# Attention value products of GpSimd summed by VectorE alone, with one V block and reciprocals in PSUM

## What was changed

TensorE's sums of GpSimd's value products (`sum_values`) go away. VectorE reduces those products itself, in a `pool_reduction` ahead of each divide. So that the summed index is innermost, GpSimd makes the products in the order (q, d, k) in place of (k, q, d); then all chunks have V in one order, and the fourth weight block goes. The two divides of a group become one. The reciprocals go to PSUM, into the score columns of the group's fourth chunk, which are free by then; TensorE's sums of the third and fourth chunk therefore wait for the divide of the group two before.

```diff
-        wqkv, bqkv = sb("w_qkv", [P, 4 * E]), sb("b_qkv", [P, 4 * E])
+        wqkv, bqkv = sb("w_qkv", [P, 3 * E]), sb("b_qkv", [P, 3 * E])
...
-        parts_of = lambda c: (0, E, 2 * E) if c % CU == CU - 1 else (E, 2 * E, 0)
-        columns_of = lambda c: slice(E, 4 * E) if c % CU == CU - 1 else slice(0, 3 * E)
-        pv_pool = sb("pv_prod_pool", [P, H, H, D])
+        pv_pool = sb("pv_prod_pool", [P, H * E])
...
-        sums = sb("sums", [P, DVE_PV, E])
+        sums = sb("sums", [P, CU, E])
...
+        recip = [ps[:, 2 * g + 1, HH:HH + CU * H] for g in range(2)]
-        t_acc, o_acc = ps[:, 6, :], ps[:, 7, 0:E]
+        t_acc = ps[:, 6, :]
...
             def value_products(t, b, g):
-                need(pool, pv_summed, v)
-                pr = prob_sb[g][:, :].rearrange("p (q k) -> p k q", q=H)
-                at_v = parts_of(c)[2]
-                val = qkv[b][:, c, at_v:at_v + E].rearrange("p (k d) -> p k d", k=H)
-                nc.gpsimd.tensor_tensor(
-                    pv_pool[:, :, :, :],
-                    pr.unsqueeze(3).to_broadcast([P, H, H, D]), val.unsqueeze(2).to_broadcast([P, H, H, D]),
-                    ALU.mult).then_inc(pv_prod_ready, 1)
+                need(pool, pool_sum_v, v)
+                pr = prob_sb[g][:, :].rearrange("p (q k) -> p q k", q=H).unsqueeze(2).to_broadcast([P, H, D, H])
+                val = qkv[b][:, c, 0:E].rearrange("p (d k) -> p d k", d=D).unsqueeze(1).to_broadcast([P, H, D, H])
+                prod = pv_pool[:, :].rearrange("p (q d k) -> p q d k", q=H, d=D)
+                nc.gpsimd.tensor_tensor(prod, pr, val, ALU.mult).then_inc(pv_prod_ready, 1)
...
-                        nc.vector.reciprocal(recip[:, :], total[:, :]).then_inc(recip_v, 1)
+                        nc.vector.reciprocal(recip[g], total[:, :]).then_inc(recip_v, 1)
...
+            def pool_reduction(t, g):
+                dve.wait_ge(pv_prod_ready, 2 * t + g + 1)
+                nc.vector.tensor_reduce(sums[:, CU - 1, :].rearrange("p (q d) -> p q d", q=H),
+                                        pv_pool[:, :].rearrange("p (q d k) -> p q d k", q=H, d=D),
+                                        AX.X, ALU.add).then_inc(pool_sum_v, 1)
...
             def divide(t, b, g, full):
+                dve.wait_ge(pool_sum_v, v + 1)
-                r = recip[:, :].rearrange("p (c q) -> p c q", c=CU).unsqueeze(3).to_broadcast([P, CU, H, D])
+                r = recip[g].rearrange("p (c q) -> p c q", c=CU).unsqueeze(3).to_broadcast([P, CU, H, D])
                 o = out[b][:, :, g * CU:g * CU + CU, :].rearrange("p q c d -> p c q d")
-                nc.vector.tensor_tensor(o[:, 0:DVE_PV], sums[:, :, :].rearrange("p c (q d) -> p c q d", q=H),
-                                        r[:, 0:DVE_PV], ALU.mult)
-                dve.wait_ge(pv_summed, v + 1)
-                nc.vector.tensor_tensor(o[:, DVE_PV], o_acc.rearrange("p (q d) -> p q d", q=H), r[:, DVE_PV],
+                nc.vector.tensor_tensor(o, sums[:, :, :].rearrange("p c (q d) -> p c q d", q=H), r,
                                         ALU.mult).then_inc(norm_v, 1)
...
             def sum_scores(t, b, g, js):
...
+                    if j == 2:
+                        need(pe, norm_v, v - 1)
...
-            def sum_values(t, g):
-                v = 2 * t + g
-                pe.wait_ge(pv_prod_ready, v + 1)
-                need(pe, norm_v, v)
-                for k in range(H):
-                    last = nc.tensor.matmul(o_acc, ident[:, :], flat(pv_pool[:, k, :, :]),
-                                            start=k == 0, stop=k == H - 1)
-                last.then_inc(pv_summed, 1)
```

More of the change, by code:

```diff
@@ L80, in attend @@
         sgn, mag = sb("sgn", [P, 2, NB]), sb("mag", [P, 2, NB])
-        wqkv, bqkv = sb("w_qkv", [P, 4 * E]), sb("b_qkv", [P, 4 * E])
-        b_round, b_rest, b_next = sb("b_round", [P, 4 * E], F32R), sb("b_rest", [P, 4 * E]), sb("b_next", [P, 4 * E], F32R)
-        b_parts, share = sb("b_parts", [P, 4 * E], F32R), sb("share", [P, P], F32R)
+        wqkv, bqkv = sb("w_qkv", [P, 3 * E]), sb("b_qkv", [P, 3 * E])
+        b_round, b_rest, b_next = sb("b_round", [P, 3 * E], F32R), sb("b_rest", [P, 3 * E]), sb("b_next", [P, 3 * E], F32R)
+        b_parts, share = sb("b_parts", [P, 3 * E], F32R), sb("share", [P, P], F32R)
         x = [sb(f"x{b}", [P, C, E]) for b in range(2)]
@@ L103, in attend @@
         prob_sb = [sb(f"prob_last{g}", [P, HH]) for g in range(2)]
-        total, recip = sb("row_sum", [P, CU * H]), sb("row_recip", [P, CU * H])
-        sums = sb("sums", [P, DVE_PV, E])
+        total = sb("row_sum", [P, CU * H])
+        sums = sb("sums", [P, CU, E])
         out = [sb(f"out{b}", [P, H, C, D]) for b in range(2)]
@@ L118, in attend @@
             sem("row_max_v"), sem("less_max_v"), sem("prob_a"), sem("row_sum_v"), sem("row_recip_v"))
-        pv_prod_ready, pv_summed = sem("pv_prod_ready"), sem("pv_summed")
-        pv_mult_v, pv_sum_v, norm_v = sem("pv_mult_v"), sem("pv_sum_v"), sem("norm_v")
+        pv_prod_ready = sem("pv_prod_ready")
+        pv_mult_v, pv_sum_v, pool_sum_v, norm_v = sem("pv_mult_v"), sem("pv_sum_v"), sem("pool_sum_v"), sem("norm_v")
         stored = [sem(f"out_stored{b}") for b in range(2)]
         score = [ps[:, 2 * g:2 * g + 2, :].rearrange("p a (b s) -> p (a b) s", b=2) for g in range(2)]
+        recip = [ps[:, 2 * g + 1, HH:HH + CU * H] for g in range(2)]
         q_acc = [ps[:, 4 + j, 0:3 * E] for j in range(2)]
-        t_acc, o_acc = ps[:, 6, :], ps[:, 7, 0:E]
+        t_acc = ps[:, 6, :]
         x_dram = io["x"].rearrange("n (p c) e -> n p c e", c=C)
@@ L189, in score_products @@
                     need(pool, qk_summed, k - QK_RING + 1)
-                    at_q, at_k, _ = parts_of(c)
+                    at_q, at_k = E, 2 * E
                     q = qkv[b][:, c, at_q:at_q + E].rearrange("p (d h) -> p d h", d=D)
@@ L372, in product @@
                     dve.wait_ge(qkv_copied, t * C + c + 1)
-                    at_v = parts_of(c)[2]
-                    val = qkv[b][:, c, at_v:at_v + E].rearrange("p (d k) -> p d k", d=D)
+                    val = qkv[b][:, c, 0:E].rearrange("p (d k) -> p d k", d=D)
                     nc.vector.tensor_tensor(pv_dve[j][:, :, :, :],
@@ L413, in batch @@
                     pass
-                elif b == 1:
-                    divide(t - 1, 0, 1, 16 * i)
-                else:
-                    divide(t - 1, 1, 1, 16 * i - 16)
+                else:
+                    pool_reduction(t - 1, 1)
+                    divide(t - 1, 1 - b, 1, 16 * i if b == 1 else 16 * i - 16)
                 row_sum(t, 0)
@@ L424, in batch @@
                     dve.wait_ge(stats_v, t + 3)
+                pool_reduction(t, 0)
                 divide(t, b, 0, 16 * i)
@@ L474, in _ @@
                 batch(NB - 2 + b, b, more=b == 0, far=False)
+            pool_reduction(NB - 1, 1)
             divide(NB - 1, 1, 1, NB // 2 * 16 - 16)
@@ L500, in project @@
                     need(pe, qkv_copied, k - 1)
-                    nc.tensor.matmul(q_acc[c % 2], hT[:, c * P:c * P + P], wqkv[:, columns_of(c)],
+                    nc.tensor.matmul(q_acc[c % 2], hT[:, c * P:c * P + P], wqkv[:, :],
                                      start=True, stop=False)
-                    nc.tensor.matmul(q_acc[c % 2], share[:, :], b_parts[:, columns_of(c)],
+                    nc.tensor.matmul(q_acc[c % 2], share[:, :], b_parts[:, :],
                                      start=False, stop=True).then_inc(qkv_mm, 1)
@@ L532, in batch @@
                 sum_scores(t, b, 1, range(2, CU))
-                sum_values(t, 0)
                 if more:
@@ L540, in batch @@
                             project(t + 1, range(k, k + 1))
-                sum_values(t, 1)
             pe.wait_ge(mod_v, 6)
@@ L1336 @@
         "x": a["attn_x"], "cT": a["c"].T, "wmod": a["wmod"], "ident": np.eye(P, dtype=f32),
-        "w_qkv": np.concatenate([a["attn_Wv"].T[:, order], a["attn_Wq"].T[:, order], a["attn_Wk"].T[:, order],
-                                 a["attn_Wv"].T], 1),
-        "b_qkv": np.concatenate([a["attn_bv"][order], a["attn_bq"][order], a["attn_bk"][order], a["attn_bv"]]),
+        "w_qkv": np.concatenate([a["attn_Wv"].T[:, order], a["attn_Wq"].T[:, order], a["attn_Wk"].T[:, order]], 1),
+        "b_qkv": np.concatenate([a["attn_bv"][order], a["attn_bq"][order], a["attn_bk"][order]]),
         "WoT": a["attn_Wo"].T, "bo": a["attn_bo"], "gate_w": a["ffn_gate_w"], "gate_b": a["ffn_gate_b"],
```

## The computation

```python
n, s, e = x.shape                # 8, 1024, 128
h, d = H, D                      # 16 heads of 8
def proj(W, b):
    y = jnp.einsum('nse,fe->nsf', x, W) + b
    return y.reshape(n, s, h, d).transpose(0, 2, 1, 3)
Q, K, V = proj(Wq, bq), proj(Wk, bk), proj(Wv, bv)
scores = jnp.einsum('nqhd,nkhd->nhqk', Q, K) * scale      # per token 16 x 16
attn = jax.nn.softmax(scores, axis=-1)
out = jnp.einsum('nhql,nlhd->nqhd', attn, V)
```

## The kernel as it stood

| | before |
|---|---|
| median of 3 runs | 1033.11 us (1032.99 to 1034.91) |
| profiled execution | 1036.07 us, span 1034.2 us |
| PE (TensorE) busy over the span | 811.9 us (79%) |
| DVE (VectorE) busy over the span | 649.3 us (63%) |
| POOL (GpSimd) busy over the span | 663.2 us (64%) |
| ACT (ScalarE) busy over the span | 303.7 us (29%) |
| L193, GpSimd query-key products | x64, 235.2 us |
| L207, GpSimd value products | x16, 65.2 us |
| L513, TensorE sums of scores | x1024, 230.4 us |
| L522, TensorE sums of value products | x512, 62.5 us |
| L375 / L382, VectorE value products / their sums | x48, 107.2 us / x48, 107.8 us |

### One profiled run, no edit

How to read it: one execution, slowest core, us unless ns; L and a number is a source line. 1 busy time by engine, 2 the same in 40 slices (tenths; PEclk the granted TensorE clock), 3 DMA queues, 4 the chain that set the end, 5 groups by cost and what they waited for, 6 DMA issues and landing times. The chain is left out here.

```text
span 1034.2 us, 14474 instructions
## 1 busy us (share of the span) xinstructions
PE 811.9 (79%) x4705; PEld 700.8 (68%) x4705; DVE 649.3 (63%) x1179; ACT 303.7 (29%) x501; POOL 663.2 (64%) x403
## 2 busy tenths in 40 slices
PE   4895999999999982678689949206999999999700
PEld 3784788888888872678457737205999999999600
DVE  4449898999999895799672213103555555555338
ACT  3312243132432110311143414003445544455200
POOL 3967497987979863465347777770555555555653
PEclk9898899999999995766589979656999999999955
DMA  5990100101010002342121111112555555555176
GB/s 170 213 202 5 41 21 22 41 1 41 12 29 21 1 20 90 123 177 83 67 83 62 52 49 52 52 52 76 171 169 162 162 168 164 171 167 154 57 262 230
DMA packets 79504, 100.63 MB, mean 97 GB/s; under 512 B 25872, under 2 KB 52144, under 8 KB 79344
## 3 DMA queue, kind: packets, MB, share of 16 engines
q1 hardware_dynamic: 70384, 81.46, 28.0%
q0 software_dynamic: 9088, 18.76, 5.4%
HBM read 58.46 MB, written 37.53 MB: 93 GB/s over the span
## 5 line engine op out<-in xcount | busy, mean ns | idle before, releaser
L193 POOL TENSOR_TENSOR attend_qk_prod<-attend_qkv 128x2048 f32<-128x2048 f32 x64 | 235.2, 3702 | 68.9 <-ACT attend_qkv L263 68.9
L1084 POOL DMA_INDIRECT results_scratch<-expert_y,expert_row x156 | 149.8, 960 | 137.6 <-DVE expert_y L1202 99.5
L513 PE MATMUL ps<-attend_qk_prod,ident 128*128 128x256 f32 x1024 | 230.4, 383 | 0.0
L513 PEld LDWEIGHTS ps<-attend_qk_prod,ident 128*128 128x128 f32 x1024 | 196.0, 193 | 29.5
L842 POOL DMA_INDIRECT slots_scratch<-h_rows,slot x128 | 126.6, 989 | 64.5 <-issue 38.4
L1155 ACT ACTIVATE expert_hid<-ps,w_b 128x512 f32<-128x512 f32 x156 | 106.5, 688 | 138.5 <-PE ps L1109 138.3
L1117 PE MATMUL ps<-w_b,expert_hid 128*128 128x128 f32 x1248 | 145.6, 275 | 0.0
L1117 PEld LDWEIGHTS ps<-w_b,expert_hid 128*128 128x128 f32 x1248 | 142.4, 192 | 0.1
L382 DVE TENSOR_REDUCE attend_sums<-attend_pv_prod_dve 128x128 f32<-128x2048 f32 x48 | 107.8, 2272 | 0.0
L375 DVE TENSOR_TENSOR attend_pv_prod_dve<-ps,attend_qkv 128x2048 f32<-128x2048 f32 x48 | 107.2, 2260 | 0.0
L1176 DVE CAST expert_x_high<-ps 128x512 fp32r<-128x512 f32 x39 | 27.0, 692 | 115.0 <-PE ps L1098 115.0
(11 more groups left out here) (155 smaller groups left out, 1196.9 us busy)
## 6 DMA issues: line engine op xcount, KB each, us to landing
slots_scratch<-attend_zeros SPq DMA_DIRECT2D x4, 2535.0 KB, 32.3
expert_x<-slots_scratch SPq DMA_DIRECT2D x39, 260.0 KB, 3.0
w_b<-in_w_pack SPq DMA_DIRECT2D x39, 258.0 KB, 2.5
w<-in_w SPq DMA_DIRECT2D x39, 256.0 KB, 2.7
combine_y<-results_scratch SPq DMA_DIRECT2D x16, 512.0 KB, 7.1
attend_x<-in_x SPq DMA_DIRECT2D x8, 512.0 KB, 4.3
o_scratch<-attend_out SPq DMA_DIRECT2D x8, 512.0 KB, 3.3
merge_o<-o_scratch SPq DMA_DIRECT2D x8, 512.0 KB, 3.5
```

The source lines that it names most:

```text
L193: nc.gpsimd.tensor_tensor(qk_prod[c % QK_RING][:, :, :, :], q.unsqueeze(3).to_broadcast([P, D, H, H]), kk.unsqueeze(2).to_broadcast([P, D, ...
L513: last = nc.tensor.matmul(score[g][:, j, :], ident[:, :], flat(qk_prod[c % QK_RING][:, d, :, :]), start=d == 0, stop=d == D - 1)
L1084: nc.gpsimd.indirect_dma_start(scr["results"], bass.IndirectOffsetOnAxis(ap=row[b][:, q:q + 1], axis=0), y[b][:, q, :], None).then_inc(y_s ...
```

## Measured

Run time went up by 2.6%.

The changed kernel takes 1060.86 us (median of 4 runs, 1060.24 to 1063.29) against 1033.84 us for the kernel before beside it: a ratio of 1.026 with a 95% interval of 1.0243 to 1.0278, so 2.6% slower. The forecast was 1032 us with a range to 1041. The profiled spans differ by 1061.5 - 1034.2 = 27.3 us, and the store of the last batch starts 430.2 - 403.0 = 27.2 us later, so all of it is lost in the attention.

The account below looks back on a forecast made before the run. VectorE alone was to set the steady batch's period: 4.4 - 2.7 - 0.7 - 1.1 = -0.1 us a batch, nothing in five batches, with the ends cancelling. Forecast 1032 us, 8 times in 10 between 1023 and 1041.

Parts of the forecast that it names:

- The reductions: On VectorE in each steady batch: two added reductions of 2.2 us each back to back, +4.4 us.
- The divide: On VectorE: with reciprocals in PSUM both divides take about 0.6 us, -2.5 us, and -0.2 us for merged small divides.
- The wait for the scores: On VectorE: TensorE, relieved of two sums of 3.73 us, runs ahead, so the 0.73 us wait goes.
- The clock: TensorE, idle 8 us a batch, loses granted clock and delays scores; 2 us in each of six batches give 1045 us.
- The deviation: VectorE's wait for ScalarE's deviation: the reduction gives ScalarE time, of 1.65 us about 0.5 stays, -1.1 us a batch.
- The ends: Seventh batch gains about 3 us; the last gives it back; first batch and shorter prologue a microsecond either way.

## Looking back

### Why the prediction was wrong

**The main cause.** The change loads VectorE, which sets the period of a batch, with two reductions of 2.4 us each, start to start. Two of the repayments that the forecast counted on failed. Another operation of VectorE, the layer norm's offset, took over the wait for GpSimd (0.27 to 2.47 us). And VectorE waited longer for the scores, not less (0.73 to 2.64 us), because TensorE's freed time became an idle stretch right ahead of them, and the matmuls behind it ran at a lower clock. A steady batch went from 43.40 to 47.99 us. With both of these removed, the kernel took 1038.2 us and a batch 43.05 us, where the changed kernel took 1060.9 us; each removal alone (the offset with one operand in PSUM, and TensorE's order altered so that the scores come ahead of the idle stretch) gave 12 us (1048.9 and 1048.6 us).

**The reductions.** Forecast: +4.4 us a batch. Measured: 2.41 and 2.42 us, +4.8. Nearly right in size. But it was not a plain sum: in the half of a batch between the row maxima of group 0 and group 1 the reduction cost nothing, once TensorE's chain set the time. Without the reductions' work that half stayed at 23.0 us, against 22.9 with it, and the wait for the scores rose from 2.64 to 4.36 us.

**The divide.** Forecast: with the reciprocals in PSUM it no longer waits for GpSimd, -2.7 us. The operation did as forecast: 0.69 us in both halves, where the longer one had taken 3.09. The step failed in treating this as a gain for the period. The next operation of VectorE with two SBUF operands, the layer norm's offset of 128 x 8, rose from 0.27 to 2.47 us, and ended within 0.03 us of GpSimd's products. With one of its operands in PSUM it took 0.16 us. The trace of the kernel before showed this wait once: its first offset took 3.13 us and ended at 32.60 us, where three quarters of a row of four GpSimd products had passed (21.66 us and 3/4 of 14.54 us make 32.57). Nor did the PSUM reciprocals bring their 2.5 us a batch: back in SBUF, the steady period was 48.1 us, as with them in PSUM, and the kernel 5.8 us slower, most of it by the divides of the last two batches. What the PSUM reciprocals gain once the offset no longer waits was not measured.

The Trainium skill, page "SBUF — State Buffer", section "Who interferes with whom", states that a VectorE instruction with two SBUF inputs contends with a GpSimd instruction that reads SBUF, whichever comes second blocks, and that one with at most one SBUF input, outside the two-port performance modes, does not. This case's traces agree, on both sides: the offset's 2.47 and 0.16 us, and GpSimd's pair of products, which took 7.74 us in place of 7.30 where a divide with two SBUF operands ran among them.

**The wait for the scores.** Forecast: TensorE, freed of two sums of 3.73 us, runs ahead, and the wait of 0.73 us goes. This step failed outright: the wait grew to 2.64 us. TensorE's instructions are in a fixed order, and the second half of the transposes stood ahead of the scores of group 1. It waited 7.63 us for ScalarE's copy, which stands behind the exponential, which follows VectorE's row maximum of group 0. Of TensorE's idle time of 10.1 us a batch (48.00 - 37.88), 7.63 us fell there. From there on it needs the transposes, two sums of 32 matmuls and two projections, 222.3 - 203.9 = 18.4 us, where the kernel before, with the same order, needed 16.1 us, and VectorE came to wait for them. So the order kept the freed time from helping, and the growth of the wait is the time that the matmuls lost behind the idle stretch. With the scores of two chunks moved ahead of those transposes the wait was gone and that half of a batch took 20.2 us in place of 22.9; the idle stretch and the slow matmuls then fell into the other half, where nothing waited for them.

**The clock.** The forecast named it as the way to a slower kernel: TensorE idle for 8 us loses granted clock. It did: the first 32 matmuls behind the idle stretch took 8.99 us, the next 7.07 us, and those 1.9 us are as large as the growth of the wait. The two moved together with the order unchanged: extra matmuls for TensorE cut its idle time to 4.05 us, the 32 matmuls to 8.35 us and the wait by the same 0.65 us, and in the run with the offset's operand in PSUM, batches with 8.26 and 9.61 us had waits of 1.91 and 3.25 us. In one batch of the run without the reductions' work the matmuls took 7.07 us in the old order, and that half of the batch lasted 20.6 us in place of 23.0; VectorE's own work there is 20.3 us in the changed kernel, so the full clock alone would have left a wait of about 0.3 us, an estimate. With the order altered the mean clock still was 0.92 a batch and no time was lost to it, so the clock costs time only where its slow matmuls are waited for.

**The deviation.** Forecast: of 1.65 us of waiting for ScalarE 0.5 stays. Measured: none stays. But the offset stands right behind it, and took the time back in its wait for GpSimd.

**The ends.** The seventh batch was to gain 3 us and lost 0.7; the last was to give back 3 us and lost 3.3. The forecast's sum for the steady batches (43.3 us) was reached only with both waits removed (43.05 us a batch), and the loss at the end stayed even then, 3.3 us.

The range was too narrow for what the text itself had named: 2 us a batch for the clock, 1045 us. That and the offset came together.

### What to carry to other kernels

Where VectorE and GpSimd block one another, freeing one operation moves the wait to the next operation that meets the same condition: list all operations with two SBUF operands that follow in the same stretch, and count a gain only at the end of the GpSimd product. Time taken from an engine is worth something only if its fixed order lets it start the needed work earlier: ask what its next instruction waits for, and whether that follows from the very engine one hoped to help. If the freed time becomes one idle stretch, ask also which matmuls stand behind it, as they may run at a lower clock. Split a period at the waits and give each part its own limit, as the same reduction was free in one half and cost its full length in the other.

### What the runs showed of the hardware beyond what was expected

GpSimd's value products, 2048 a partition, took 4.08 us in the order (k, q, d), with a broadcast innermost, and 4.52 us in the order (q, d, k), with the summed index innermost on both operands; its query-key products took 3.7 us. VectorE's reductions hardly waited for the value products (0.2 us in ten).

A scalar_tensor_tensor on 8 numbers a partition with both operands in SBUF lasted anywhere from 0.17 to 3.38 us; in the steady batches the long ones ended with a GpSimd product. Behind one idle stretch of TensorE a batch, 32 matmuls took 8.26 to 9.61 us in place of 7.07, and the length of the stretch did not order them: 8.35 us behind 4.05 us, 8.26 and 9.61 us behind 5.40 us, 8.99 us behind 7.63 us, and behind 4.00 us once 9.06 and once 7.07 us.
